# First aggregation of a graph attention layer: the target's attention term by a second indirect gather

### What is the reference?

```python
def gat_conv(x, src, dst, W, a_s, a_d, b, heads, ch):
    h = (x @ W).reshape(-1, heads, ch)
    al_s = jnp.einsum('nhc,hc->nh', h, a_s)
    al_d = jnp.einsum('nhc,hc->nh', h, a_d)
    e = jax.nn.leaky_relu(al_s[src] + al_d[dst], NEG_SLOPE)
    m = jax.ops.segment_max(e, dst, num_segments=N)
    ex = jnp.exp(e - m[dst])
    denom = jax.ops.segment_sum(ex, dst, num_segments=N)
    alpha = ex / denom[dst]
    out = jax.ops.segment_sum(alpha[:, :, None] * h[src], dst, num_segments=N)
    return out.reshape(-1, heads * ch) + b
loop = jnp.arange(N)                       # every node also has an edge to itself
src = jnp.concatenate([edge_index[0], loop])
dst = jnp.concatenate([edge_index[1], loop])
h1 = jax.nn.relu(gat_conv(x, src, dst, W1, att_src1, att_dst1, b1, H, C1))
return gat_conv(h1, src, dst, W2, att_src2, att_dst2, b2, 1, OUT)
```

### What was edited?

The table is also seen as rows of eight numbers, of which the last in a node's row are its al_s and al_d. GpSimd issues a second indirect DMA per tile that fetches these eight numbers for every edge's target. The transposes of the selection matrices, their copies and the small matmuls are gone, and with them three tiles and three semaphores. The wait for the own rows moves from TensorE to VectorE.

```diff
-        sources = [T(f"sources{b}", [P, GROUP], I32) for b in range(SLOTS)]
+        sources = [T(f"sources{b}", [P, 2, GROUP], I32) for b in range(SLOTS)]
+        ad_index = T("ad_index", [P, NT], I32)
+        adg = [T(f"adg{b}", [P, GROUP, 2 * H]) for b in range(SLOTS)]
-        selT = T("selT", [TN, GROUP, P])
-        ad = T("ad", [P, GROUP, 2, H])
...
             def gather(g, b, k):
+                pool.wait_ge(place_ready, 4)
                 wait_count(pool, sums_ready, (g - 2) * GROUP)
-                nc.gpsimd.tensor_copy(sources[b][:], windows[:, bass.ds(g * GROUP, GROUP), 0]).then_inc(pool_chain, 1)
+                nc.gpsimd.tensor_copy(sources[b][:, 0, :], windows[:, bass.ds(g * GROUP, GROUP), 0])
+                nc.gpsimd.tensor_copy(sources[b][:, 1, :], ad_index[:, bass.ds(g * GROUP, GROUP)]).then_inc(pool_chain, 1)
                 hold(pool, pool_chain, g + 1, v["waits_passed"])
                 for j in range(GROUP):
                     pool.indirect_dma_start(gat[b][:, j, :], None, table,
-                                            bass.IndirectOffsetOnAxis(ap=sources[b][:, j:j + 1], axis=0)).then_inc(gathered[b], 16)
+                                            bass.IndirectOffsetOnAxis(ap=sources[b][:, 0, j:j + 1], axis=0)).then_inc(gathered[b], 16)
+                    pool.indirect_dma_start(adg[b][:, j, :], None, logits_of,
+                                            bass.IndirectOffsetOnAxis(ap=sources[b][:, 1, j:j + 1], axis=0)).then_inc(gathered[b], 16)
...
         def _(act):
             def select(g, b, u):
-                if u == 6:
-                    act.wait_ge(selp_ready, g + 1)
-                    wait_count(act, ad_ready, g)
-                    for q in range(2):
-                        ins = nc.scalar.activation(selT[:, q * 4:q * 4 + 4, :], selp[:, q * 4:q * 4 + 4, :], ACT.Copy)
-                    ins.then_inc(selT_ready, 1)
+                pass
...
+            nc.vector.tensor_scalar(ad_index[:], windows[:, :, 1], float(N - 1), float(PER_ROW), ALU.min, ALU.mult).then_inc(place_ready, 1)
+            dve.wait_ge(place_ready, 3)
+            nc.vector.tensor_scalar(ad_index[:], ad_index[:], float(PER_ROW - 1), None, ALU.add).then_inc(place_ready, 1)
...
-                    dve.wait_ge(ad_ready, g + 1)
-                    chain.link(nc.vector.tensor_copy(ad[:], small[:, AD:AD + 2 * R].rearrange("p (j s h) -> p j s h", j=GROUP, s=2)))
...
-                    dve.wait_ge(gathered[b], 16 * GROUP * k + 16 * GROUP)
-                    nc.vector.tensor_tensor(sc[:, 0], gat[b][:, :, F:F + H], ad[:, :, 1, :], ALU.add)
-                    chain.link(nc.vector.tensor_tensor(sc[:, 1], ad[:, :, 0, :], ad[:, :, 1, :], ALU.add))
+                    dve.wait_ge(gathered[b], 32 * GROUP * k + 32 * GROUP)
+                    nc.vector.tensor_tensor(sc[:, 0], gat[b][:, :, F:F + H], adg[b][:, :, H:2 * H], ALU.add)
+                    chain.link(nc.vector.tensor_tensor(sc[:, 1], adg[b][:, :, 0:H], adg[b][:, :, H:2 * H], ALU.add))
...
         def _(pe):
             def select(g, b, u):
-                if u == 6:
-                    pe.wait_ge(sel_ready, g + 1)
-                    wait_count(pe, selT_ready, g)
-                    for j in range(GROUP):
-                        ins = nc.tensor.transpose(selp[:, j, :], sel[b][:, j, :], ident[:])
-                    ins.then_inc(selp_ready, 1)
+                pass
 
             def weigh(g, b, k, u):
-                if u == 0:
-                    pe.wait_ge(selT_ready, g + 1)
-                    pe.wait_ge(own_loaded[b], 32 * k + 32)
-                    wait_count(pe, w_ready, g)
-                    for j in range(GROUP):
-                        ins = nc.tensor.matmul(small[:, AD + j * 2 * H:AD + (j + 1) * 2 * H], selT[:, j, :], own[b][:, j, F:F + 2 * H],
-                                               start=True, stop=True)
-                    ins.then_inc(ad_ready, 1)
```

More of the change, by code:

```diff
@@ L639, in phase_aggregate @@
     nc, sem, sb, ps = v["nc"], v["sem"], v["sb"], v["ps"]
-    D, NG, H, F, COLS = (v[n] for n in ("D", "NG", "HEADS", "HID", "W1COLS"))
+    N, D, NG, NT, H, F, COLS = (v[n] for n in ("N", "D", "NG", "NT", "HEADS", "HID", "W1COLS"))
     C = F // H
@@ L647, in phase_aggregate @@
     OC = v["W2COLS"]
-    AD, ROW, MAX, NEW, SUM = 0, 2 * R, 2 * R + 2 * P, 3 * R + 2 * P, 4 * R + 2 * P
+    ROW, MAX, NEW, SUM = 0, 2 * P, R + 2 * P, 2 * R + 2 * P
     assert SUM + 2 * R <= 512
+    logits_of = table.rearrange("n (a b) -> (n a) b", b=2 * H)
+    PER_ROW = COLS // (2 * H)
+    assert F == (PER_ROW - 1) * 2 * H
     with ExitStack() as ctx:
@@ L676, in phase_aggregate @@
         aggT = [T(f"aggT{q}", [P, KF, TN]) for q in range(2)]
-        selp = ps(ctx, "g_selp", [TN, GROUP, P])
         small = ps(ctx, "g_small", [P, 512])
@@ L687, in phase_aggregate @@
         res_stored = [S(f"res_stored{b}") for b in range(SLOTS)]
-        place_ready, sel_ready, selp_ready, selT_ready, ad_ready = (
-            S(n) for n in ("place_ready", "sel_ready", "selp_ready", "selT_ready", "ad_ready"))
+        place_ready, sel_ready = S("place_ready"), S("sel_ready")
         sc_ready, rows_ready, runs_ready, max_ready, df_ready, exp_ready, ex_ready, msg_ready = (
@@ L791, in _ @@
                                            op0=ALU.add, op1=ALU.subtract).then_inc(place_ready, 1)
-            dve.wait_ge(place_ready, 2)
-            chain = Chain(dve, dve_chain, 10)
+            nc.vector.tensor_scalar(ad_index[:], windows[:, :, 1], float(N - 1), float(PER_ROW), ALU.min, ALU.mult).then_inc(place_ready, 1)
+            dve.wait_ge(place_ready, 3)
+            nc.vector.tensor_scalar(ad_index[:], ad_index[:], float(PER_ROW - 1), None, ALU.add).then_inc(place_ready, 1)
+            chain = Chain(dve, dve_chain, 9)
             chain_t = Chain(dve, tile_chain, 2)
@@ L854, in tile @@
                     dve.wait_ge(w_ready, g + 1)
+                    dve.wait_ge(own_loaded[b], 32 * k + 32)
                 wait_count(dve, aggp_ready, g * GROUP + u - 1)
@@ L894, in weigh @@
                     pe.wait_ge(ex_ready, g + 1)
+                    pe.wait_ge(sel_ready, g + 1)
+                    wait_count(pe, w_ready, g)
                     for j in range(GROUP):
```

### Where does the old version spend its time?

The page is one execution under the profiler, slowest core; times in us unless marked ns, Lnnn a source line. Parts: engine busy times, 40 slices in busy tenths (PEclk is TensorE's granted clock), DMA queues, the critical chain, the costliest instruction groups (busy, mean ns, idle before and its releaser), DMA issues.

```text
span 3786.3 us, 62375 instructions
## 1 busy us (share of the span) xinstructions
PE 3553.6 (94%) x20425; PEld 3081.9 (81%) x20425; DVE 2462.0 (65%) x6111; ACT 2195.0 (58%) x3665; POOL 669.2 (18%) x712
## 2 busy tenths in 40 slices
PE   7776888849999999999999999999999999999999
PEld 5555666638888888888888888888888888888888
DVE  6554777846666666666666666666666666666665
ACT  2332444417666666666666666666666666666665
POOL 3334333232102101111021021021010110210000
PEclk9998999969999999999999999999999999999999
DMA  7555555531101101101011011011011010110000
GB/s 177 145 143 138 154 138 144 133 83 29 28 23 34 33 24 29 32 24 35 23 34 35 17 39 29 23 34 31 27 29 32 26 34 23 35 34 17 23 6 12
DMA packets 190927, 199.40 MB, mean 53 GB/s; under 512 B 63428, under 2 KB 170362, under 8 KB 190602
## 3 DMA queue, kind: packets, MB, share of 16 engines
q1 hardware_dynamic: 134362, 124.24, 12.3%
q0 software_dynamic: 26240, 64.08, 6.4%
q10 hardware_dynamic: 30000, 7.07, 1.0%
HBM read 133.00 MB, written 62.32 MB: 52 GB/s over the span
## 4 chain that ended last, share of the span: by engine, by line
PE 77%; POOL 1%; issue 1%; DVE 0%; ACT 0%; ACTq 0%; DVEq 0%; POOLq 0%
PE e_u L1426 46%; PE e_y L1442 24%; PE e_misc L1510 2%; PE e_misc L1478 1%; PE e_misc L1471 1%; PE e_misc L1463 1%; PE e_misc L1452 1%; PE e_misc L1496 1%; PE e_misc L1487 0%; POOL e_adg L1114 0%; POOL e_gat L1112 0%; PE e_misc L1523 0%; PE e_misc L1518 0%; PE e_misc L1517 0%; DVE e_z L1317 0%
## 5 line engine op out<-in xcount | busy, mean ns | idle before, releaser
L1141 ACT ACTIVATE e_h<-e_u,bn_shift,bn_scale 128x500 f32<-128x500 f32 x1280 | 984.5, 769 | 872.7 <-PE e_u L1426 872.6
L1204 DVE TENSOR_TENSOR e_h_lo<-e_h,e_h_hi 128x500 fp32r<-128x500 f32 x1280 | 866.2, 679 | 907.9 <-ACT e_h_hi L1143 898.7
L1143 ACT ACTIVATE e_h_hi<-e_u,bn_shift,bn_scale 128x500 fp32r<-128x500 f32 x1280 | 972.3, 760 | 0.0
L1442 PE MATMUL e_y<-Wo_lo,e_h_hi 128*125 128x256 f32 x2560 | 721.7, 282 | 0.0
L1442 PE MATMUL e_y<-Wo_hi,e_h_hi 128*125 128x256 f32 x2560 | 719.7, 281 | 0.3 <-DVE e_res L1220 0.3
L1442 PE MATMUL e_y<-Wo_hi,e_h_lo 128*125 128x256 f32 x2560 | 718.7, 281 | 0.0
L1426 PE MATMUL e_u<-e_z_hi,fW_hi 128*128 128x500 f32 x1280 | 526.2, 411 | 10.8 <-issue 10.8
L1220 DVE SCALAR_TENSOR_TENSOR e_res<-e_y,e_share,e_res 125x256 f32<-125x256 f32 x1280 | 533.8, 478 | 1.6 <-PE e_y L1442 1.6
L1426 PE MATMUL e_u<-e_z_hi,fW_lo 128*128 128x500 f32 x1280 | 500.9, 391 | 0.0
L1426 PE MATMUL e_u<-e_z_lo,fW_hi 128*128 128x500 f32 x1280 | 500.1, 391 | 0.0
L1426 PE MATMUL e_u<-e_h_hi,fW_hi 128*128 128x500 f32 x1280 | 498.3, 389 | 0.0
(11 more groups left out here) (203 smaller groups left out, 4252.1 us busy)
## 6 DMA issues: line engine op xcount, KB each, us to landing
h_table<-hrow POOLq DMA_DIRECT2D x40, 515.6 KB, 4.7
g_own<-h_table SPq DMA_DIRECT2D x20, 924.0 KB
h_table<-g_res SPq DMA_DIRECT2D x20, 903.0 KB
e_own<-h_table SPq DMA_DIRECT2D x40, 451.5 KB
xin<-in_x SPq DMA_DIRECT2D x40, 448.0 KB
e_res<-in_x SPq DMA_DIRECT2D x40, 448.0 KB
out<-e_res SPq DMA_DIRECT2D x40, 448.0 KB
stage_fW<-in_L_ffn_W ACTq DMA_DIRECT2D x16, 256.0 KB, 7.0
```

The source lines that it names most:

```text
L1141: nc.scalar.activation(h[l][:, c, :], up[l][:, c, 0:W], ACT.Relu, bias=shift[l][:, e, c:c + 1], scale=scale[l][:, e, c:c + 1])
L1143: nc.scalar.activation(h_hi[l][b][:, c, :], up[l][:, c, 0:W], ACT.Relu, bias=shift[l][:, e, c:c + 1], scale=scale[l][:, e, c:c + 1]).then_ ...
L1204: nc.vector.tensor_tensor(h_lo[l][b][:, c, :], h[l][:, c, :], h_hi[l][b][:, c, :].bitcast(F32), ALU.subtract).then_inc(lo_ready[l], 1)
L1442: ins = nc.tensor.matmul(yp[:, j, :], hh[:, c, j * TN:(j + 1) * TN], ww[:, e, c, :], start=(n == 0), stop=(n == len(terms) - 1))
```

### How long did it take before?

| what | before |
|---|---|
| time, median of 3 runs | 3795.17 us (3787.98 to 3797.72) |
| profiled execution, own time | 3788.01 us |
| its span | 3786.3 us |
| granted TensorE clock, mean | 0.977 |
| TensorE matmul busy | 3553.6 us (94%) |
| VectorE busy | 2462.0 us (65%) |
| ScalarE busy | 2195.0 us (58%) |
| GpSimd busy | 669.2 us (18%) |

### Faster or slower?

Change in run time: +1.0%.

| what | after |
|---|---|
| time, median of 4 runs | 3832.01 us (3830.34 to 3840.79) |
| before, median of 4 runs | 3796.44 us (3787.98 to 3800.14) |
| ratio after to before | 1.0102, 95% interval 1.0078 to 1.0125 |
| profiled execution, own time and span | 3833.15 us, 3831.4 us |
| granted TensorE clock, mean | 0.968 |

The account below looks back on a forecast made before the run. GpSimd was taken as the bound of the first aggregation: 1.15 + 16 x 1.264 = 21.4 us a group, twenty groups from 325.5 ending near 753. The end was to move 7 us, giving 3802 us, range 3790 to 3818.

Parts of the forecast that it names:

- GpSimd becomes the bound: First aggregation: with sixteen gathers a group instead of eight, GpSimd sets the pace, at 21.4 us a group against 21.84 before.
- A gather costs 0.984 + 0.28 us, so a group takes 21.4 us and the kernel 3802: First aggregation on GpSimd: each gather 984 ns plus 0.28 us between issues, sixteen a group; the end moves 7 us.
- term for GpSimd's own work: First aggregation: GpSimd's copies and waits, 1.15 us, plus sixteen gathers at 1.264 us, make 21.4 us a group.
- The way to clearly slower: First aggregation: VectorE and doubled transfers stretch every issue to 1.16 us; group 24.2 us, kernel about 3858; slower given 0.28.
- The other engines could run a group in 18 to 19 us: First aggregation: without small matmuls, transposes, their copies and the 2.69 us stall, TensorE, VectorE and ScalarE need 18 to 19 us.
- The first group waits for sixteen issues: Start of the first aggregation: the first group waits for all sixteen issues; the groups' start is reckoned near 325.5 us.
- what follows the last scores is unchanged: After the first aggregation: nothing there holds removed work, so the end moves by about 8 us or a little less.

### Why was the prediction wrong?

**The main cause of the loss.** The second gathers doubled GpSimd's issues, which made GpSimd the pace of the stage, and with GpSimd busy all the time one issue in nearly every group began under VectorE's multiply of the gathered rows, which held it up. In the changed kernel 19 of 320 issues began inside that multiply and took 2.52 us on average instead of 0.98, 29 us in all. With the multiply's weights read from PSUM, and one small exponential more on ScalarE to put them there, 36 issues began inside it and took 0.95 us, and the kernel fell from 3832.01 to 3803.58 us: 24 to 28 us of the loss, since the kernel before took 4.4 us less beside that run. The other 11.5 us stayed with sixteen issues a group and none of them held. Issued in the kernel before and left unused, the second gathers alone cost 49.7 us, of which 33 lie in 19 issues held in the same way.

**GpSimd becomes the bound: right.** After the change VectorE waits 101.4 us for the second gathers, and GpSimd starts group after group without waiting for TensorE's sums. With the second gathers left out, and zeros in their place, the changed kernel takes 3759.39 us.

**A gather costs 0.984 + 0.28 us, so a group takes 21.4 us and the kernel 3802: the step that failed.** The 0.984 was a mean over a stage in which GpSimd stood still for half of each group, and the multiply fell into that pause. It could not hold for sixteen issues, which leave no pause. Gathers took 1104 and 1062 ns, and a group took 23.23 us. Where the collision was taken away by the weights in PSUM, the means were 985 and 966 ns, a group took 21.62 us, and the kernel 3803.58 us, 11.5 us above the 3792.08 of the kernel before beside it, where 7 us were forecast. So the term for GpSimd's own work was nearly right, and a term for its contention with VectorE was missing, worth 24 to 28 us. That 3803.58 lies so near to the forecast 3802 is in part luck, as the kernel before was faster in that comparison.

**The clue was in the trace before.** A gather of 2.23 us at 347.39, beside a multiply from 346.50 to 348.78, was the one gather of 160 that began inside it. A single outlier among 160 looks like noise; that it lies under the longest VectorE instruction of the stage shows it as the price of an overlap that was rare.

**The way to clearly slower named that VectorE would stretch the issues: right in kind, wrong in size.** It gave every issue 1.16 us and the kernel 3858 us. In fact one issue a group was held, to 2.52 us on average, and the others not at all; the doubled transfers stretched none, since with the weights in PSUM and as many transfers no issue took over 1.20 us.

**The other engines could run a group in 18 to 19 us: too low.** Without the second gathers a group took 20.07 us, where it had taken 21.84. The removed matmuls, transposes, copies and the 2.69 us stall were worth 1.8 us a group, not some 3; what holds a group at 20 us stays open. This changed little here, since GpSimd set the pace.

**The first group waits for sixteen issues and what follows the last scores is unchanged: right.** The first group's source copy came at 326.67 us, where 325.5 was reckoned with, and the last rows landed 1.7 us after the last issue (789.62 + 0.95 to 792.30), where 3 were allowed. From the last scores to the next stage it took 39 us before and after.

On the held issues: the Trainium skill, in "SBUF — State Buffer", section "Who interferes with whom", says that a VectorE instruction with two SBUF inputs contends with a GpSimd instruction that reads SBUF, that what they share is an exclusive lock, and that the order of issue decides which of the two blocks. The runs agree for the gathers: all 19 that began inside the multiply with two SBUF inputs were held, none of the 14 that began before it was (0.94 to 1.05 us), and none of the 36 that began inside it with one input in PSUM (0.95 us). The multiplies behind those 14 took their 2.28 us all the same. The same section reports a probe in which such an instruction did not stall GpSimd's DMA; these gathers, whose indices lie in SBUF, were stalled.

### What carries over to other kernels?

A mean duration read while an engine has pauses does not hold once the change fills the pauses: ask which long instruction of another engine fell into them, and look at the longest records of the instruction, not the mean or the median alone. Count the issues that indirect gathers add on GpSimd, here about 1.25 us each (0.95 and 0.30 to the next) for eight columns as for 264, against that engine's idle time in the stage. Where GpSimd must issue beside a long VectorE operation on two tensors, moving one operand to PSUM freed the issues here at no cost in the operation's length (2.28 us both ways); it took one more small exponential on ScalarE (0.20 us) a group.

### What did the runs show of the hardware?

A gather of eight numbers per row costs its issuer as much as one of 264: 0.945 and 0.966 us at the median in the changed kernel. A multiply of 128x2048 numbers with both inputs in SBUF held every issue that began inside it, 19 of 19 in the changed kernel: each took 1.99 to 3.01 us and ended 0.81 to 0.83 us after the multiply. The 14 issues that began 0.14 to 0.83 us before it were not held. The same multiply with its small broadcast operand in PSUM held none of the 36 that began inside it. Beside the building of the selection matrices, eight short VectorE instructions of 0.29 us, an issue took 1.03 us on average against 0.98.
